# Deformable sampling and window attention on one core: offsets read from PSUM, tap weights built by rows, and a new order of the sampling slots

## Chip, cores, metric

One core of a Trainium2 chip. The time is that of the whole program in microseconds on the device; everything is float32. Before the change the median of three runs is 11564.41 us (11548.56 to 11569.23).

## What is computed

Sixteen images of 128 channels and 56 x 56 pixels go through four layers, each adding to or replacing the image:

- layer 0: group normalisation, a whitening matrix per group of 16 channels (found by power iteration over the whole batch, once, at the start), used as a 1 x 1 convolution with a residual;
- layer 1: a deformable convolution. A depthwise 3 x 3 convolution, layer norm and GELU give for each pixel, 16 groups and 9 taps two offsets and a mask logit, all by one projection with bias (432 numbers a pixel). The mask is a softmax over the 9 taps. Each tap samples the projected image bilinearly at its offset place; the weighted sum is projected and added to the image;
- layer 2: attention in 64 windows of 7 x 7 pixels and one token each, with 16 heads; then the tokens of all windows attend to each other (layer norm, GELU, queries and keys, softmax), and their weights mix the windows' pixels; a projection adds the result to the image;
- layer 3: a mask from each channel's centre of mass, ReLU, a 3 x 3 convolution over 128 channels, added.

The sampling of layer 1, as the kernel does it, is exact while all offsets are under one pixel: then bilinear sampling is a sum over the 5 x 5 neighbours of a pixel, with weights made from max(0, 1 - |d|) in either direction:

```python
samp = (v00 * (1 - wx) + v01 * wx) * (1 - wy) + (v10 * (1 - wx) + v11 * wx) * wy
return jnp.einsum('hwpc,hwp->hwc', samp, m)
```

For larger offsets there is a slow branch (`far_sample`), which is not taken with these inputs.

## The kernel before

Each engine has its own program, and they meet by semaphores. After the set-up, the samples run in a loop of 15 turns with two stages, `windows(i, i + 1)` and `sample_tiles(i + 1, i)`. In the first, the window attention of sample i (32 pairs of windows, s = 0 to 31) is laid over the preparation of sample i + 1 (`before_first`, `before_last`, `before4`, `before5`): whitening, depthwise convolution, layer norm, GELU, and for the first tile also offsets, mask and tap weights (from pair `OFF_AT` = 24 on). In the second, the deformable sampling of sample i + 1 is laid over the rest of layers 2 and 3 of sample i (`after_windows`). The first sample has its sampling alone, the last its windows and `rest` alone.

The image is cut into 112 patches (8 x 14) of 7 rows and 4 pixels, one patch a partition. A tile c (`TR` = 7 of them) is one row of all patches. For each tile the sampling does, per kernel row dy (`SHIFTS` = 5), one slot s = 5c + dy, 35 in all:

- VectorE, `multiply` (L1617 on): five neighbours of all pixels times their tap weights, 2560 elements a partition, into a ring of two buffers (`prod`);
- TensorE, `sum_taps`: adds them up in PSUM banks 3 and 4 by matmuls with the identity (L844, L846).

When the five slots of tile c are through, ScalarE copies the sum (`taps_sum`, L1184), TensorE turns it (`turn_sum`, L854, L856), ScalarE copies (`turned_sum`, L1190), TensorE projects it and adds the image (`project_out`, L862, L863), ScalarE writes the image (`sampled`, L1196) and VectorE takes statistics (`sampled_stats`, L1632).

Beside this, the weights of tile c + 1 are made. TensorE projects the 432 numbers in halves of two pixels (`project`, L677, banks 6 and 7). VectorE adds the bias and moves them to SBUF (`offsets`, L1563), takes the maximum over taps and subtracts it (`shift_mask`, L1575, L1576); ScalarE takes the exponential (`exp_mask`, L1175) and makes relu(-d), relu(d) and 1 - |d| of the offsets (`hats`, L1165 to L1170; L1168 also sums how far offsets are out of range); VectorE sums and normalises the mask (L1582, L1588), multiplies it into the y factors (`rows_by_mask`, L1595) and adds the nine products of x and y factors into the 25 weights `kw` (`by_column`, L1602 and L1608, one product of 1728 and three additions of 576 elements for each of three columns). All of `by_column` stands in the slot dy = 4, before the next tile's first product. `kw` is zeroed by GpSimd (L527).

`after_windows(i, q)` is called for two half-slots q = 2s and 2s + 1 of every slot, on each of the three engines, with its work placed by the number q:

| q | what | engine |
|---|---|---|
| 2 to 3 | layer norm and GELU of tokens | VectorE, ScalarE |
| 4 to 12 | transposes, queries and keys (L878), scores, softmax, transposes | all |
| 13 to 33 | aggregation rows (L934, two of three q) and window projections (L944, every third) | TensorE |
| the same | copies of aggregation rows (L1245) | ScalarE |
| 17 to 35 | addition of a window projection and statistics (L1796, L1799) | VectorE |
| 36 to 43 | group norm, centre of mass (L1809 to L1830), mask (L1833, L1837), ReLU (L1235) | all |
| 44 to 64 | 3 x 3 convolution, 21 steps of three matmuls (L659), three a chunk | TensorE |
| 48 to 66 | addition of a conv chunk (L1842), every third q | VectorE |

On TensorE a slot's order is: `sum_taps`, half-slot 2s, the sampling's own projections, half-slot 2s + 1.

At the end of the sampling all engines finish tile 7 (sum, turning, projection, residual, statistics), then jump back in the loop, read the flag `far` (`is_far`, `far_sample`), and begin the next windows stage: VectorE with the whitening weights (L1641), statistics and a copy of the image (L1731), TensorE with the whitening matmuls (L626). `l1_s` releases GpSimd's memsets for the windows (L533). SyncE stores windows and loads them back, loads `wqk2` once the first tap weights are built (`k_s`), loads windows as aggregation frees their buffers, and stores chunks of the result when added (`c3_s`).

## Time and profile before

| | |
|---|---|
| median of three runs | 11564.41 us |
| the profiled execution, its time / its span | 11575.8 / 11573.8 us |
| TensorE busy, share of the span | 9025.2 us, 78% |
| VectorE | 7134.2 us, 62% |
| ScalarE | 3558.1 us, 31% |
| GpSimd | 192.9 us, 2% |
| chain that ended last | PE 56%, DVE 26%, issue 10%, ACT 5%, DMA 1% |
| mean granted clock of TensorE | 0.865 of 2.4 GHz |

PE is TensorE's matmuls, PEld its weight loads, DVE VectorE, ACT ScalarE, POOL GpSimd, SP SyncE. A float32 matmul stands as two instructions. "Idle before" is time in which the engine did nothing just before the instructions of a row, and the arrow says what ended it; "issue" is time for which the profile shows no releaser. PEclk is the granted clock as a share of 2.4 GHz. A matmul's end is modelled, so distances between starts are safer than durations.

### The profile page before, as it was taken

The numbers are of one execution on the slowest core, as the hardware profiler recorded it, in microseconds if no ns is written. First come the engines' busy times: TensorE is split into PE (matmuls) and PEld (weight loads), VectorE is DVE, ScalarE is ACT, GpSimd is POOL, SyncE is SP. The second block draws the span as 40 slices with busy tenths as digits, with TensorE's granted clock in tenths as the row PEclk, the third lists the DMA queues.
The fourth block names the chain that finished last, engine by engine and source line by source line (L and its number), as shares of the span: only waits on it lengthen the run. The fifth ranks groups of instructions, "written<-read, shape, count | busy, mean of one in ns | idle before, by whom it ended". The sixth has DMA issues, their size and how long they took to land.

```text
span 11573.8 us, 287991 instructions
## 1 busy us (share of the span) xinstructions
PE 9025.2 (78%) x124926; PEld 4936.2 (43%) x124926; DVE 7134.2 (62%) x8465; ACT 3558.1 (31%) x5090; POOL 192.9 (2%) x253
## 2 busy tenths in 40 slices
PE   5558787787877878687787868778787877878777
PEld 5324344353444435344343534435353443534444
DVE  2374756657476575847657485665847566574763
ACT  0023333242333324233332433324233332423322
POOL 0000000000000000000000000000000000000000
PEclk7679898898988889898888889889898888989888
DMA  4001101011110101111011111101011010101101
GB/s 98 16 0 33 39 26 43 21 38 31 35 41 19 46 25 33 35 34 43 18 42 30 30 37 33 42 18 40 27 36 39 26 43 22 42 28 35 41 17 50
DMA packets 230321, 391.86 MB, mean 34 GB/s; under 512 B 25200, under 2 KB 166480, under 8 KB 221776
## 3 DMA queue, kind: packets, MB, share of 16 engines
q1 hardware_dynamic: 229008, 372.66, 11.3%
q8 instruction: 1030, 16.88, 0.6%
q14 instruction: 283, 2.32, 0.1%
HBM read 192.47 MB, written 130.55 MB: 28 GB/s over the span
## 4 chain that ended last, share of the span: by engine, by line
PE 56%; DVE 26%; issue 10%; ACT 5%; DMA 1%; DVEq 0%; SPq 0%; ACTq 0%; POOL 0%; POOLq 0%
PE ps L659 11%; PE ps L844 9%; PE ps L715 8%; DVE arena L1608 6%; DVE arena L1602 6%; DVE arena L1627 4%; PE ps L723 4%; PE ps L748 4%; PE ps L764 4%; PE ps L737 2%; PE ps L944 2%; PE ps L934 1%; PE ps L677 1%; PE ps L673 1%; PE ps L560 1%
## 5 line engine op out<-in xcount | busy, mean ns | idle before, releaser
L844 PE MATMUL ps<-arena,ident 64*64 64x512 f32 x5600 | 1922.0, 724 | 1307.7 <-DVE arena L1627 1307.7
L846 PE MATMUL ps<-arena,ident 48*64 48x512 f32 x5600 | 1927.0, 725 | 0.0
L1627 DVE TENSOR_TENSOR arena<-arena 112x2560 f32<-112x2560 f32 x560 | 1572.7, 2808 | 11.3 <-PE ps L846 2.8
L844 PEld LDWEIGHTS ps<-arena,ident 64*64 64x64 f32 x5600 | 520.5, 157 | 2421.5 <-issue 2413.8
L1704 DVE TENSOR_REDUCE arena<-ps 128x16 f32<-128x800 f32 x512 | 505.3, 987 | 933.7 <-PE ps L737 926.0
L715 PE MATMUL ps<-arena,wqk 128*128 128x400 f32 x2048 | 941.7, 584 | 89.2 <-DVE arena L1713 54.5
L1698 DVE COPY arena<-ps 128x400 f32<-128x400 f32 x512 | 294.4, 575 | 1062.6 <-PE ps L715 1062.6
L659 PE MATMUL ps<-vp,convw 128*128 128x448 f32 x2016 | 821.9, 551 | 24.8 <-ACT vp L1235 24.8
L659 PE MATMUL ps<-vp,dwc 128*128 128x448 f32 x2016 | 786.6, 543 | 8.3 <-ACT arena L1054 7.5
L1608 DVE TENSOR_TENSOR arena<-arena 112x576 f32<-112x576 f32 x1008 | 764.4, 758 | 34.9
L723 PE MATMUL ps<-wv,arena 128*64 128x256 f32 x4096 | 624.1, 429 | 166.9 <-ACT arena L1120 155.9
L748 PE MATMUL ps<-ident,arena 128*128 128x128 f32 x4096 | 611.8, 297 | 174.6 <-ACT arena L1054 66.3
L764 PE MATMUL ps<-arena 64*64 64x33 f32 x32768 | 652.5, 230 | 61.2 <-DVE arena L1722 35.3
L1602 DVE TENSOR_TENSOR arena<-arena 112x1728 f32<-112x1728 f32 x336 | 656.7, 1955 | 6.8
L764 PEld LDWEIGHTS ps<-arena 64*64 64x64 f32 x32768 | 587.2, 145 | 162.2 <-issue 161.0
L715 PEld LDWEIGHTS ps<-arena,wqk 128*128 128x128 f32 x2048 | 343.4, 205 | 580.6 <-issue 221.3
L1245 ACT ACTIVATE arena<-ps 128x1024 f32<-128x1024 f32 x224 | 205.5, 917 | 1239.5 <-PE ps L934 1239.5
L748 PEld LDWEIGHTS ps<-ident,arena 128*128 128x128 f32 x4096 | 485.5, 151 | 224.0 <-issue 128.0
L659 PEld LDWEIGHTS ps<-vp,convw 128*128 128x128 f32 x2016 | 368.3, 190 | 480.5 <-issue 455.6
L1114 ACT ACTIVATE arena<-arena 128x800 f32<-128x800 f32 x512 | 447.1, 873 | 389.5 <-DVE arena L1706 388.9
L737 PEld LDWEIGHTS ps<-arena 32*64 32x64 f32 x32768 | 406.7, 136 | 357.3 <-issue 348.7
L1120 ACT ACTIVATE arena<-ps 128x512 f32<-128x512 f32 x512 | 304.4, 595 | 814.0 <-PE ps L748 813.9
(280 smaller groups left out, 12386.6 us busy)
## 6 DMA issues: line engine op xcount, KB each, us to landing
windows_out<-arena SPq DMA_DIRECT2D x1024, 100.0 KB
arena<-windows_out SPq DMA_DIRECT2D x224, 256.0 KB, 3.9
arena<-windows_out SPq DMA_DIRECT2D x224, 192.0 KB, 3.3
arena<-in_wqk SPq DMA_DIRECT2D x16, 2048.0 KB, 9.0
arena<-in_x_t SPq DMA_DIRECT2D x16, 1568.0 KB, 10.4
arena<-in_x SPq DMA_DIRECT2D x16, 1568.0 KB, 7.5
arena<-arena SPq DMA_DIRECT2D x32, 784.0 KB
out_x<-xb SPq DMA_DIRECT2D x112, 224.0 KB, 2.6
```

The source lines that it names most:

```text
L659: mm = nc.tensor.matmul(ps[:, bank, 0:CH], weights[:, tap, :], vp[:, ROWS * k + dy:ROWS * k + dy + ROWS, dx:dx + W], start=(tap == 0), sto ...
L715: nc.tensor.matmul(ps[:, 5 - m % 2, 0:NWY * NTOK], wqk[:, m * C:(m + 1) * C], xwb[b % 2][:, :, 0:NTOK], start=True, stop=True).then_inc(qk ...
L723: mm = nc.tensor.matmul(ps[hh * SLOT:(hh + 1) * SLOT, 4, wi * 256:(wi + 1) * 256], xwb[b % 2][:, 2 * pr + wi, :], wv[:, hh * 256:(hh + 1) ...
L737: mm = nc.tensor.matmul(ps[wi * SLOT:(wi + 1) * SLOT, r, place * NTOK:(place + 1) * NTOK], qk[b % 2][32 * r:32 * r + 32, m, w:w + SLOT], q ...
L748: mm = nc.tensor.transpose(ps[:, 4 + q, k * C:(k + 1) * C], e_sb[u][:, 8 * q + 2 * k:8 * q + 2 * k + 2, :], ident)
L764: mm = nc.tensor.matmul(ps[wi * SLOT:(wi + 1) * SLOT, 6 + hh, (kk * 4 + r) * VD:(kk * 4 + r + 1) * VD], et[u][hh * SLOT:(hh + 1) * SLOT, a ...
L844: nc.tensor.matmul(ps[half, 3, :], ident[0:SLOT, 0:SLOT], prod[0:SLOT, ring(c, dy), dx, :], start=(s < 2), stop=(s >= TAPS - 2), skip_grou ...
L846: mm = nc.tensor.matmul(ps[half, 4, :], ident[SLOT:PT, SLOT:], prod[SLOT:PT, ring(c, dy), dx, :], start=(s < 2), stop=(s >= TAPS - 2), ski ...
L1602: ownm.step(V.tensor_tensor(tt[0:PT, :].rearrange("p (b n) -> p b n", b=3), hat[0:PT, :, 1, :], hat[0:PT, aa, 0:1, :].to_broadcast([PT, 3, ...
L1608: ins = V.tensor_tensor(k5, k5, tt[0:PT, bb * HN:(bb + 1) * HN].rearrange("p (x y n) -> p x y n", x=3, y=3), ALU.add)
L1627: V.tensor_tensor(prod[0:PT, ring(c, dy), :, :].rearrange("p k (n e) -> p k n e", e=CG), taps.to_broadcast([PT, SHIFTS, N64, CG]), for_tap ...
L1704: ownb.step(V.tensor_reduce(mxs[u].rearrange("p (r m) -> p r m", r=4), sv, AX.X, ALU.max))
```

## The change

- **Offsets and bias.** The bias goes into PSUM by a matmul over one row of ones (`project_bias`) ahead of each projection matmul. VectorE's `offsets` is gone. `shift_mask` works in halves of two pixels straight from PSUM and writes the logits; ScalarE reads the offsets from PSUM (`read_offsets`) and `exp_mask` and `hats` work in halves. A new signal `of_h` says that ScalarE has read a half; `project` waits for it beside `of_s`.
- **Tap weights by rows.** `by_row(n, c, bb)` builds what kernel row bb adds; `multiply` of slot dy waits for the rows up to dy. Rows 0 and 1 of tile c + 1 stand in the slots dy = 3 and 4 of tile c, row 2 after the first product of tile c + 1.
- **Order in a slot.** On TensorE the sampling's own work comes right after `sum_taps`, then both half-slots; the projection of the second half moves from dy = 0 to dy = 1, turning and output projection stay at dy = 0 and 1. ScalarE's sums and copies for the sampling come first, exponential and hats at dy = 0 and 2.
- **Half-slots of `after_windows`.** Tokens from 3 on, queries and keys at 10 and 12, one aggregation row in each q from 22 to 35 with the window projection ahead of it in every second q, its additions at 26 to 38, group norm and mask at 39 to 47, convolution 48 to 68, its additions 51 to 69.
- **Column sum.** The sum over image rows (L1811) is made of three additions that fold 56 rows to 7, and a reduction of these.
- **Last tile behind the jump.** The last `sum_taps` and all that follows of tile 7 moves into `last_tiles`, called by TensorE and ScalarE at the start of the loop's body, before `far_sample`; VectorE takes the last statistics in `windows`, after the whitening weights, and signals `l1_s` there.

```diff
+            def project_bias(t, bank):
+                at = slice(32 * (t % 2), 32 * (t % 2) + 1)
+                nc.tensor.matmul(ps[0:PT, bank, 0:OFFS], ones[at, :], offb_row[at, :], start=True, stop=False)
+
             def project_tile(n, c, t, bank):
-                return nc.tensor.matmul(ps[0:PT, bank, 0:OFFS], y1g[:, c, t], offw[:, :], start=True, stop=True)
+                return nc.tensor.matmul(ps[0:PT, bank, 0:OFFS], y1g[:, c, t], offw[:, :], start=False, stop=True)
...
             def project(n, c, half):
                 pe.wait_ge(y1_g.sem, y1_g.at(n, c + 1))
+                pe.wait_ge(of_h.sem, of_h.at(n, 2 * c + half))
                 pe.wait_ge(of_s.sem, of_s.at(n, 2 * c + half))
+                project_bias(0, 6)
+                project_bias(1, 7)
                 project_tile(n, c, 2 * half, 6)
                 project_tile(n, c, 2 * half + 1, 7).then_inc(of_p.sem, 1)
...
-                elif 13 <= q < 13 + 3 * WS:
-                    nb, step = (q - 13) // 3, (q - 13) % 3
-                    if step < 2:
-                        aggregate(i, 2 * nb + step)
-                    else:
-                        project_windows(i, nb)
+                elif 22 <= q < 24 + 2 * WS:
+                    if q >= 24 and q % 2 == 0:
+                        project_windows(i, (q - 24) // 2)
+                    if q < 22 + 2 * WS:
+                        aggregate(i, q - 22)
...
-                elif 44 <= q < 44 + 3 * CHUNKS:
-                    k, dy = (q - 44) // 3, (q - 44) % 3
+                elif 48 <= q < 48 + 3 * CHUNKS:
+                    k, dy = (q - 48) // 3, (q - 48) % 3
...
                         s = c * SHIFTS + dy
-                        sum_taps(n, c, dy)
-                        if i is not None:
-                            after_windows(i, 2 * s)
-                        if dy == 0:
+                        if s < TR * SHIFTS - 1:
+                            sum_taps(n, c, dy)
+                        if dy == 0 and c:
+                            turn_sum(n, c - 1)
+                        elif dy == 1:
                             if c + 1 < TR:
                                 project(n, c + 1, 1)
...
                             if c:
-                                turn_sum(n, c - 1)
-                        elif dy == 1 and c:
-                            project_out(n, c - 1)
+                                project_out(n, c - 1)
                         elif dy == 3 and c + 2 < TR:
                             project(n, c + 2, 0)
                         if i is not None:
+                            after_windows(i, 2 * s)
                             after_windows(i, 2 * s + 1)
...
+            def last_tiles(n):
+                sum_taps(n, TR - 1, SHIFTS - 1)
                 turn_sum(n, TR - 1)
                 project_out(n, TR - 1)
...
             with pe.Fori(0, N - 1) as i:
+                last_tiles(i)
                 far_sample(i)
                 windows(i, i + 1)
                 sample_tiles(i + 1, i)
```

ScalarE, the offsets:

```diff
+            def read_offsets(n, c, half):
+
+                h = hats_of(n, c, half)
+                act.wait_ge(of_s.sem, of_s.at(n, 2 * c + half + 1))
+                if c == 0:
+                    act.wait_ge(y1_g.sem, y1_g.at(n))
+                act.wait_ge(k_s.sem, k_s.at(n, 3 * c))
+                offs = ps[0:PT, off_bank(c):off_bank(c) + 2, 0:2 * P9 * G1].rearrange("p t (q g) -> p q t g", g=G1)
+                nc.scalar.activation(h[1], offs, ACT.Abs)
+                nc.scalar.activation(h[2], offs, ACT.Relu)
+                nc.scalar.activation(h[0], offs, ACT.Relu, scale=-1.0).then_inc(of_h.sem, 1)
```

VectorE:

```diff
+            def shift_mask(n, c, half):
+
+                dve.wait_ge(of_p.sem, of_p.at(n, 2 * c + half + 1))
+                dve.wait_ge(k_s.sem, k_s.at(n, 3 * c))
+                in_psum = ps[0:PT, off_bank(c):off_bank(c) + 2, 2 * P9 * G1:OFFS]
+                mx = mx1[0:PT, half * N64 // 2:(half + 1) * N64 // 2]
+                ownm.step(V.tensor_reduce(mx.rearrange("p (t g) -> p t g", t=2),
+                                          in_psum.rearrange("p t (q g) -> p t g q", g=G1), AX.X, ALU.max))
...
-            def by_column(n, c, aa):
+            def by_row(n, c, bb):
+
                 tt, hat = offsets_of(c)
-                ownm.settle()
-                ownm.step(V.tensor_tensor(tt[0:PT, :].rearrange("p (b n) -> p b n", b=3), hat[0:PT, :, 1, :],
-                                          hat[0:PT, aa, 0:1, :].to_broadcast([PT, 3, HN]), ALU.mult))
-                if aa == 0:
+                if bb:
+                    dve.wait_ge(k_s.sem, k_s.at(n, 3 * c + bb))
+                else:
+                    ownm.settle()
+                ownm.step(V.tensor_tensor(tt[0:PT, :].rearrange("p (a n) -> p a n", a=3), hat[0:PT, :, 0, :],
+                                          hat[0:PT, bb, 1:2, :].to_broadcast([PT, 3, HN]), ALU.mult))
...
-                if dy == 0:
-                    dve.wait_ge(k_s.sem, k_s.at(n, c + 1))
+                if dy < 3:
+                    dve.wait_ge(k_s.sem, k_s.at(n, 3 * c + dy + 1))
...
                         multiply(n, c, dy)
+                        if c and dy == 0:
+                            by_row(n, c, 2)
                         if i is not None:
                             after_windows(i, 2 * s)
...
+                        if ahead and dy in (0, 2):
+                            shift_mask(n, c + 1, dy // 2)
+                        if c and dy == 3:
+                            sampled_stats(ownm, n, c - 1)
...
                         if i is not None:
                             after_windows(i, 2 * s + 1)
-                sampled_stats(n, TR - 1)
-                ownm.settle()
+                        if ahead and dy == 2:
+                            sum_mask(n, c + 1)
+                            norm_mask(n, c + 1)
+                        elif ahead and dy == 3:
+                            rows_by_mask(n, c + 1)
+                            by_row(n, c + 1, 0)
+                        elif ahead and dy == 4:
+                            by_row(n, c + 1, 1)
```

## Rows read from the trace of the kernel before

**Rows 1.** Windows of sample 7: its seven tiles, then its windows stage

```profile
core 0: us, PE busy (x) PEld busy (x) DVE busy (x) ACT busy (x) POOL busy (x), PEclk, DMA share, GB/s
5331.10:5379.40 48.30, 31.47 (x210) 15.22 (x210) 37.68 (x35) 14.13 (x23) 1.43 (x1) 0.82 0.18 62
5379.40:5430.10 50.70, 39.42 (x728) 19.30 (x728) 39.64 (x34) 14.52 (x18) 1.43 (x1) 0.87 0.24 64
5430.10:5484.20 54.10, 43.40 (x920) 22.31 (x920) 40.00 (x34) 14.48 (x18) 1.43 (x1) 0.85 0.19 53
5484.20:5537.60 53.40, 35.42 (x370) 15.48 (x370) 39.23 (x38) 14.58 (x16) 1.43 (x1) 0.79 0.01 1
5537.60:5597.00 59.40, 40.91 (x164) 16.33 (x164) 54.12 (x46) 13.16 (x19) 1.43 (x1) 0.82 0.01 5
5597.00:5646.80 49.80, 45.06 (x184) 19.06 (x184) 37.00 (x30) 8.62 (x11) 0.00 (x0) 0.93 0.04 14
5646.80:5679.50 32.70, 28.40 (x131) 11.84 (x131) 16.73 (x12) 1.18 (x2) 0.00 (x0) 0.90 0.20 60
5009.60:5331.10 321.50, 280.67 (x4972) 171.22 (x4972) 169.80 (x250) 138.68 (x205) 3.92 (x10) 0.90 0.12 32
```

**Rows 2.** Groups of VectorE, 5331 to 5680 us: count, busy us, mean ns, idle before

```profile
L1627 DVE TENSOR_TENSOR arena<-arena 112x2560 f32<-112x2560 f32 x35 | 98.3, 2809 | 0.5
L1608 DVE TENSOR_TENSOR arena<-arena 112x576 f32<-112x576 f32 x54 | 41.0, 758 | 1.9
L1602 DVE TENSOR_TENSOR arena<-arena 112x1728 f32<-112x1728 f32 x18 | 35.2, 1956 | 0.4
L1563 DVE TENSOR_TENSOR arena<-ps,offb_row 112x864 f32<-112x864 f32 x12 | 12.6, 1052 | 10.0 <-PE ps L677 10.0
L1595 DVE TENSOR_TENSOR arena<-arena 112x1728 f32<-112x1728 f32 x6 | 11.7, 1958 | 16.1 <-ACT arena L1170 16.0
L1582 DVE TENSOR_REDUCE softmax_sum<-arena 112x64 f32<-112x576 f32 x6 | 6.9, 1142 | 7.1 <-ACT arena L1175 7.1
...
L1811 DVE TENSOR_REDUCE arena<-vp 128x56 f32<-128x3136 f32 x1 | 5.6, 5586 | 0.0
L1842 DVE SCALAR_TENSOR_TENSOR xb<-ps,cols,xb 128x448 f32<-128x448 f32 x7 | 4.8, 681 | 19.4 <-PE ps L659 19.4
```

**Rows 3.** The same, ScalarE: its copy of aggregated rows out of PSUM

```profile
L1245 ACT ACTIVATE arena<-ps 128x1024 f32<-128x1024 f32 x7 | 7.2, 1024 | 51.2 <-PE ps L934 51.2
```

**Rows 4.** The same, TensorE: window projection, aggregation, second queries and keys

```profile
L944 PE MATMUL ps<-arena,wout 128*128 128x448 f32 x56 | 23.2, 558 | 0.9 <-ACT arena L1245 0.9
L934 PE MATMUL ps<-arena 64*32 64x64 f32 x1568 | 20.8, 229 | 1.5 <-ACT arena L1245 1.3 <-issue 0.2
...
L878 PE MATMUL ps<-arena 128*128 128x64 f32 x64 | 7.6, 276 | 0.6 <-ACT arena L1209 0.6
```

**Rows 5.** Order of time, TensorE: start us, us, line, [idle before]

```profile
5586.85 0.64 PE L844 MATMUL ps<-arena,ident 64*64 64x512 f32 x1
...
5589.58 4.78 PE L659 MATMUL ps<-vp,convw 128*128 128x448 f32 x12
5600.01 1.08 PE L844 MATMUL ps<-arena,ident 64*64 64x512 f32 x1 [5.65 <-DVE arena L1627]
...
5605.32 3.03 PE L659 MATMUL ps<-vp,convw 128*128 128x448 f32 x6
5608.19 1.61 PE L677 MATMUL ps<-offw,arena 128*112 128x432 f32 x4
5609.64 0.33 PE L854 MATMUL ps<-stack,arena 128*128 128x64 f32 x2
...
5611.36 2.49 PE L659 MATMUL ps<-vp,convw 128*128 128x448 f32 x6
```

**Rows 6.** Order of time, VectorE, from the last residual to the image copy

```profile
5690.62 0.63 DVE L1632 BATCH_NORM_STATS2 mvs<-xa 128x6 f32<-128x448 f32 x1 [11.23 <-ACT xa L1196]
5697.25 0.35 DVE L1641 SCALAR_TENSOR_TENSOR w0s<-w,r,ident 128x128 f32<-128x128 f32 x1 [6.00 <-issue]
...
5699.52 1.79 DVE L1731 COPY xb<-xa 128x3136 f32<-128x3136 f32 x1 [1.41 <-issue]
```

237 lines of the change are left out of this document (112 added, 125 removed).

## The prediction

> **What bounds the kernel now.** I read the sampling stage tile by tile first (busy time per stretch), then the costliest lines of VectorE there with what each waited for, then the order of time of TensorE and VectorE. One sample repeats fifteen times: about 321 us of windows and 348.4 us of sampling with the previous sample's ending laid into it (the seven tiles of [rows 1] summed), then some 20 us until the next window stage moves. No engine is full in the sampling: in the third tile TensorE is busy 43.4 and VectorE 40.0 of 54.1 us, in the fourth 35.4 and 39.2 of 53.4 [rows 1]. The two take turns. VectorE waits 16.0 us for ScalarE's hats, 7.1 for its exponential, 10.0 for the offset projection and 19.4 for conv results [rows 2]; TensorE waits while VectorE builds tap weights, 13 us in one block (three products at 1956 ns and nine additions at 758 ns [rows 2]). After an idle of 5.65 us the granted clock is at its lower level, 1.2 GHz: the next tap sum takes 5.3 us (5600.01 to 5605.32) where one at 2.4 GHz takes 2.7 (5586.85 to 5589.58) [rows 5]. So what counts is who stands behind whom in each of the 35 slots. I wrote out, slot by slot and, when each engine gets to its next piece, with durations from rows 2 to 5. For the last tile of before this gives its end within 1 us of the 32.7 that the trace has.
>
> **Durations used.** A product row is 2.8 us; a tap sum 2.7 at the higher clock, 5.3 as the first one after an idle like that of 5.65; a projection half (two tiles) 1.5 (5608.19 to 5609.64); turning a sum 1.7, and an output projection about as much; a conv step 2.4; a window projection 23.2/7 = 3.3; an aggregation row 20.8/14 = 1.5, with ScalarE's copy of 0.8 to 1.0 before the next may start; the second layer's query-key half 7.6/2 = 3.8 [rows 3, 4, 5].
>
> **Offsets and bias from PSUM.** VectorE loses two additions of 1052 ns a tile and does its maximum and subtraction in two halves from PSUM. Whole, they cost 1142 and 758 ns in SBUF [rows 2]; halves of them 0.57 and 0.38 if time goes by elements, all of it twice if it doesn't. I take 1.1 for a pair (near the halves, as all lines here scale with size): 1.8 us saved per tile, at worst 1.9 lost. ScalarE reads 576 elements three times per half, 0.6 each by the 1.0 ns per element of its PSUM copy [rows 3], and the hats no longer hold VectorE up (most of the 16.0 us goes). What is new is on TensorE: two bias matmuls with each two projection matmuls, of the same 432 columns. No row shows a contraction over one row; at zero they are free, at the row of the projection they add 1.5 us per half at 2.4 GHz, about 3 at 1.2. I take 1.5, since the columns are the same. They stand behind the waits, directly ahead of the projection for which VectorE waits, and TensorE releases the bank only when ScalarE has read it. In the windows stage two slots get this chain: bias 1.5 to 1.9, three ScalarE reads 1.8 before that engine's own copies, against an addition and a whole maximum and subtraction taken off VectorE. Bounds 0 and +7.4 us per sample; I take +5, since that stage has TensorE busy 280.7 of 321.5 us and little cover [rows 1].
>
> **Tap weights by rows.** The same twelve instructions, in three pieces of 4.4 us: one before the last product of the tile, one after it, one after the next tile's first. The products then come at most some 10 us apart instead of 16. Nothing is saved but waiting.
>
> **The slots.** Lengths of the tiles, before [rows 1] and by my ledger:
>
> | tile | before | after | what decides |
> |---|---|---|---|
> | 1 | 48.3 | 37.6 | hats no longer waited for, 1.8 of VectorE gone, less beside it |
> | 2 | 50.7 | 48.7 | exponential queued on ScalarE behind the query-key copies |
> | 3 | 54.1 | 47.8 | no 13 us block |
> | 4 | 53.4 | 60.2 | TensorE full: a projected row and two aggregation rows in each slot |
> | 5 | 59.4 | 59.7 | VectorE full; -1.8 of the 5.6 us of the column sum [rows 2], waits for the normalised image |
> | 6, 7 to the last sum | 82.5 | 100.1 | conv |
>
> Tile 2: TensorE does sum, projection with bias, output projection and then the 3.8 us of queries and keys; ScalarE waits for that in its half-slot 13 and stands before its own exponential, so VectorE waits some 7 us. Tile 4: a slot costs TensorE 2.7 + 3.3 + 1.5 + 1.2 and about 1.2 for the copy between, 9.9 us, and up to 5 more with a projection; the eight slots 11 to 18 make 90 us. VectorE's work there is smaller. Tiles 6 and 7: conv steps move from half-slots 44 to 64 to 48 to 68. Four steps, 9.6 us, leave tile 5, where VectorE is the bound and they are hidden, for the end, where TensorE is. And the addition of a conv chunk now comes one half-slot after its last step instead of two. In slot 28 VectorE waits for it, and has then 0.7 + 2.0 + 4.4 + 2.8 us before the next product is there, while TensorE has one step of 2.4 left: idle 7.5 us, then a slow sum. Work alone makes 80 us, this idle and its clock 10, work left over from tile 5 about 5, and TensorE's own jump 3 (half of VectorE's 6.00 below; bounds 0 and 6). Sum of the tiles: 354.1 against 348.4, **+5.7 us**.
>
> **Last tile behind the jump.** Before, VectorE's statistics start at 5690.62, then 6.00 us pass in jump and far check (idle put down to issue), and the copy of the image starts at 5699.52 [rows 6]. After, VectorE jumps as soon as its last product is out, under the sum, the turning and the projection, which take 11 us (idle 11.23 [rows 6]). What is late next is the residual itself: statistics, aggregation and copy, some 2.5 us after it instead of 8.9: **-6.4**. TensorE's jump is not hidden, since conv ends just before it; it is in the ledger above. On SyncE nothing moves but the window loads, which follow the aggregation, and the last store, still 15 us ahead of the copy that waits for it; GpSimd's memsets are released with the statistics and take about 1 us.
> The Trainium skill, Advanced Engine Details and Errata, section Control Flow Timing, gives a compare-and-branch about 108 ns. By that the jump would have nothing to hide. The trace disagrees with it: 6.00 us in one place.
>
> **Sum.** Fifteen times (5.7 - 6.4 + 5) = +4.3, or +65 us. The first sample, sampled with nothing beside it, gains the 1.8 and loses the bias in its wait: 0 to +3 us for each of six tiles, +6 taken. The rest after the last sample -2. In all +69, on 11575.8 us for the profiled execution (span 11573.8): 11645. The median of the runs, 11564.4, is 11 lower, so **11634 us**, +0.6%. About 0.2%, 23 us, is what a measurement of this kernel can tell from no change; that is 1.5 us per sample, and a ledger of 35 slots is not good to 10. So the sign is not sure.
>
> **Rivals.**
> *A, interleaving wins (faster).* Place: tiles 6 and 7. If VectorE's wait in slot 28 meets a TensorE that is still behind, nobody idles. For it: TensorE's lag from tile 5 is only estimated. Against it: VectorE already waits 19.4 us for conv with two half-slots of slack [rows 2]. Without idle, slow sum and exposed jump the end is 12.5 us shorter, the sample 8.2 faster: 15 x -8.2 + 4 = -119, 11445 us. It decides from a lag of about 7 us on.
> *B, the bias costs at the lower clock.* Place: the wait of the second mask half for the projection in tiles 1, 2, 3 and 5. There TensorE comes from idles near the 5.65 us of [rows 5]; if sum and projection both run at 1.2 GHz, 2.7 and 3 us more are waited for, of which I count 3 in four tiles: +12 per sample, 11813 us. For it: granted clock 0.79 to 0.87 in those tiles [rows 1]. Against: idles get shorter.
> *C, the jump gives nothing.* If what stands as 6.00 us of issue is spent after the residual again (code fetched late), the 6.4 stay: +96, 11730 us. By the figure of the Trainium skill's Advanced Engine Details and Errata it would be this too, less TensorE's 3 us a sample: 11685. The change would then not do what it says.
> *D, it all cancels*: +-23 us.
>
> **How the numbers follow.** Forecast (slower by 0.2 to 1.5%) 0.40; A 0.34; B 0.10; C 0.05; D 0.11. I give A that much since it needs only 6 us per sample, less than the ledger is good for. Faster by over 0.2%: 0.34; within: 0.11; slower: 0.55. The range takes in A, with the bias at nothing added (15 x 4 = 60 less, rarely both), and most of B: 11420 to 11800. The slower case alone: 11590 to 11800.
>
> **What would show it.** Tile lengths as in the table: the first below 40 us, tiles 6 and 7 together above 95, TensorE idle over 5 us before the product of slot 29, and no idle of VectorE put down to hats. The offset line's matmuls doubled at the same duration each. VectorE's copy of the image within 3 us of the last residual. The windows stage near 326 us. Wrong: tiles 6 and 7 under 90 us (then A), tiles 1 to 3 no shorter than before (then B), issue idle still 6 us after the residual (then C).

## The result, and the profile after

The changed kernel takes 11695.06 us (median of 4 runs, 11683.54 to 11706.54) where the kernel before took 11566.82 beside it on the same chip: ratio 1.0111, 95% interval 1.0097 to 1.0124. It is 128 us slower. The profiled execution has a span of 11698.5 us against 11573.8.

Stages are measured in the trace between starts of VectorE's products and starts of its copy of the image. "To the copy" is counted from the end of the last product and is the mean of samples 1 to 14; sampling and windows are means of 15 samples; tiles are medians of these 15.

| us | tiles 1 to 7 | sampling | to the copy | windows | first sample |
|---|---|---|---|---|---|
| before | 48.6 50.7 54.0 53.4 60.3 48.7 32.1 | 347.4 | 18.8 | 317.5 | 258.4 |
| after | 35.5 48.4 46.3 67.0 56.6 54.8 37.2 | 347.3 | 17.8 | 326.6 | 258.6 |

So the sampling as a whole is as long as before, with tiles that differ by up to 14 us, and all of the loss lies in the windows stage: 15 times 9.1 is 137 us, of which the shorter way to the copy gives 14 back.

The page's first part and the head of its chain of waits, after:

```profile
PE 9445.9 (81%) x125822; PEld 5089.0 (44%) x125822; DVE 6878.1 (59%) x8513; ACT 3645.6 (31%) x5874; POOL 206.1 (2%) x254
...
PE 62%; DVE 20%; issue 10%; ACT 6%; DMA 1%; DVEq 0%; POOL 0%; SPq 0%; ACTq 0%; POOLq 0%
```

VectorE has 256 us less to do than before, TensorE 421 more. The chain has moved from VectorE (26% to 20%) to TensorE (56% to 62%).

Windows of sample 7, its tiles and its windows stage, to be laid beside [rows 1]:

```profile
core 0: us, PE busy (x) PEld busy (x) DVE busy (x) ACT busy (x) POOL busy (x), PEclk, DMA share, GB/s
5385.90:5421.20 35.30, 27.53 (x126) 8.73 (x126) 31.28 (x32) 12.64 (x22) 1.43 (x1) 0.81 0.19 69
5421.20:5477.30 56.10, 43.39 (x232) 23.46 (x232) 36.24 (x32) 13.44 (x30) 1.43 (x1) 0.73 0.09 22
5477.30:5523.00 45.70, 38.80 (x828) 20.43 (x830) 35.55 (x32) 14.49 (x23) 1.43 (x1) 0.93 0.22 57
5523.00:5590.00 67.00, 55.60 (x1082) 27.99 (x1076) 39.79 (x40) 18.64 (x29) 1.43 (x1) 0.92 0.16 43
5590.00:5646.50 56.50, 34.65 (x134) 12.13 (x136) 50.73 (x54) 16.15 (x26) 1.43 (x1) 0.66 0.00 1
5646.50:5701.50 55.00, 45.99 (x190) 19.55 (x188) 34.88 (x30) 9.38 (x18) 0.00 (x0) 0.90 0.03 13
5701.50:5738.80 37.30, 35.95 (x157) 15.62 (x154) 20.82 (x17) 2.26 (x4) 0.00 (x0) 0.98 0.18 63
...
5054.40:5385.90 331.50, 288.72 (x4979) 174.48 (x4977) 167.49 (x249) 137.76 (x211) 5.05 (x7) 0.88 0.12 31
```

In the fourth tile TensorE is busy 55.6 us of 67.0, where it was 35.4 of 53.4. (The second tile of this sample is the only long one of the 15; their median is 48.4.)

VectorE's groups in the same sampling, beside [rows 2]:

```profile
L1628 DVE TENSOR_TENSOR arena<-arena 112x1728 f32<-112x1728 f32 x6 | 11.7, 1956 | 0.1
L1615 DVE TENSOR_REDUCE softmax_sum<-arena 112x64 f32<-112x576 f32 x6 | 6.8, 1138 | 17.4 <-ACT arena L1208 17.4
L1607 DVE TENSOR_TENSOR arena<-ps,softmax_max 112x288 f32<-112x288 f32 x12 | 5.5, 458 | 0.4
L1605 DVE TENSOR_REDUCE softmax_max<-ps 112x32 f32<-112x288 f32 x12 | 5.4, 453 | 17.8 <-PE ps L685 17.7
...
L1881 DVE SCALAR_TENSOR_TENSOR xb<-ps,cols,xb 128x448 f32<-128x448 f32 x6 | 4.1, 684 | 35.4 <-PE ps L663 35.4
```

The 16.0 us of waiting for the hats are gone (L1628). In their place VectorE waits 10 us more for the exponential (L1615), 8 more for the projection (L1605) and 16 more for conv (L1881). A pair of maximum and subtraction from PSUM costs 0.91 us.

TensorE's groups there:

```profile
L685 PE MATMUL ps<-offw,arena 128*112 128x432 f32 x48 | 23.5, 617 | 0.0
...
L682 PE MATMUL ps<-offb_row,ones 1*112 1x432 f32 x48 | 13.4, 639 | 3.0 <-DVE arena L1755 3.0
```

An instruction of the bias contracts over one row and lasts as long as the projection's over 128 (639 and 617 ns in the mean). But its 48 instructions keep TensorE busy for 13.4 us, and the projection's 48 for 23.5: the two bias matmuls of a half, one with row 0 and one with row 32 of `ones`, run side by side. One half in TensorE's order of time:

```profile
5397.65 0.98 PE L682 MATMUL ps<-offb_row,ones 1*112 1x432 f32 x4
5398.56 1.70 PE L685 MATMUL ps<-offw,arena 128*112 128x432 f32 x4
```

In each of the 180 halves of the samplings the two start within 0.05 us of each other, and the projection starts 0.91 us later (median). In the windows stage they stand apart, and each takes 0.90 us ahead of its projection.

The slot that the prediction singled out: VectorE's order of time in tile 6, then TensorE's (start us, us, line, idle before).

```profile
5687.68 0.68 DVE L1881 SCALAR_TENSOR_TENSOR xb<-ps,cols,xb 128x448 f32<-128x448 f32 x1 [4.89 <-PE ps L663]
5688.28 1.95 DVE L1628 TENSOR_TENSOR arena<-arena 112x1728 f32<-112x1728 f32 x1
5690.27 1.96 DVE L1639 TENSOR_TENSOR arena<-arena 112x1728 f32<-112x1728 f32 x1
5692.26 2.35 DVE L1645 TENSOR_TENSOR arena<-arena 112x576 f32<-112x576 f32 x3
5694.52 2.82 DVE L1662 TENSOR_TENSOR arena<-arena 112x2560 f32<-112x2560 f32 x1
```

```profile
5685.12 4.78 PE L663 MATMUL ps<-vp,convw 128*128 128x448 f32 x12
...
5697.49 1.08 PE L857 MATMUL ps<-arena,ident 64*64 64x512 f32 x1 [7.59 <-DVE arena L1662]
```

VectorE waits for the conv step of half-slot 56; then come mask times hats, the first row of tap weights and the product, and TensorE, whose next step takes 2.4 us, is idle for 7.59 us and comes back at 1.2 GHz (1.08 us a matmul instead of 0.61).

The end of the sampling, VectorE, beside [rows 6]:

```profile
5744.50 0.68 DVE L1881 SCALAR_TENSOR_TENSOR xb<-ps,cols,xb 128x448 f32<-128x448 f32 x1 [5.75 <-PE ps L663]
5751.30 0.35 DVE L1676 SCALAR_TENSOR_TENSOR w0s<-w,r,ident 128x128 f32<-128x128 f32 x1 [6.12 <-issue]
5755.20 0.63 DVE L1667 BATCH_NORM_STATS2 mvs<-xa 128x6 f32<-128x448 f32 x1 [3.55 <-ACT xa L1229]
...
5756.58 2.21 DVE L1767 COPY xb<-xa 128x3136 f32<-128x3136 f32 x1
```

The 6.12 us of jump and far check now lie ahead of the residual, and the copy starts 1.4 us after the statistics (8.9 before).

The windows stage from its 26th pair of windows on: windows of one pair each, first of the kernel after, then of the kernel before.

```profile
5316.00:5325.30 9.30, 9.11 (x156) 4.65 (x155) 4.82 (x9) 2.57 (x4) 0.00 (x0) 1.00 0.08 24
5325.30:5340.60 15.30, 13.30 (x156) 7.06 (x156) 5.10 (x9) 6.14 (x12) 0.00 (x0) 0.69 0.05 14
5340.60:5352.50 11.90, 9.58 (x149) 6.17 (x150) 4.20 (x6) 5.77 (x11) 1.44 (x1) 0.54 0.06 19
```

```profile
5273.80:5281.20 7.40, 7.12 (x152) 4.11 (x151) 4.94 (x7) 2.57 (x4) 0.00 (x0) 1.00 0.11 32
5281.20:5288.80 7.60, 7.28 (x152) 4.27 (x152) 4.97 (x8) 2.57 (x4) 0.02 (x1) 1.00 0.10 29
5288.80:5296.10 7.30, 6.43 (x155) 4.56 (x156) 5.71 (x9) 2.57 (x4) 1.42 (x1) 1.00 0.10 30
```

Three pairs that took 22.3 us take 36.5, and the granted clock falls from 1.00 to 0.69 and 0.54. TensorE's order of time shows where it begins, in the second of them:

```profile
5316.88 1.14 PE L774 MATMUL ps<-arena 64*64 64x33 f32 x64
...
5324.22 0.89 PE L747 MATMUL ps<-arena 32*64 32x50 f32 x64
5327.27 1.55 PE L758 MATMUL ps<-ident,arena 128*128 128x128 f32 x8 [2.16 <-ACT arena L1196]
5328.76 1.93 PE L774 MATMUL ps<-arena 64*64 64x33 f32 x64
```

TensorE stands 2.16 us behind ScalarE, which reads offsets from PSUM (L1194 to L1196) before it copies anything for the windows. From there on the same 64 matmuls take 1.93 us instead of 1.14. The next such wait (1.63 us) falls into the low stretch. In the mean of the 15 samples the three pairs take 35.3 us instead of 21.9; 3.0 of this come back in the last pair but one of the stage (5.7 us instead of 8.7).

### The profile page after: what moved, and what is told of

It reads as the page before. It is cut to its first block, busy times and chain, and to the rows that moved or that the text cites. A ratio compares the mean times of both kernels' runs of the same rounds, so it can differ in the third digit from the quotient of the medians.

```text
span 11698.5 us, 291312 instructions
## 1 busy us (share of the span) xinstructions
PE 9445.9 (81%) x125822; PEld 5089.0 (44%) x125822; DVE 6878.1 (59%) x8513; ACT 3645.6 (31%) x5874; POOL 206.1 (2%) x254
## 4 chain that ended last, share of the span: by engine, by line
PE 62%; DVE 20%; issue 10%; ACT 6%; DMA 1%; DVEq 0%; POOL 0%; SPq 0%; ACTq 0%; POOLq 0%
PE ps L663 12%; PE ps L857 9%; PE ps L725 8%; DVE arena L1662 5%; PE ps L733 4%; PE ps L758 4%; PE ps L774 4%; DVE arena L1639 3%; PE ps L956 3%; PE ps L946 3%; DVE arena L1645 3%; PE ps L685 2%; PE ps L747 2%; PE ps L682 1%; DVE arena L1628 1%
## 5 line engine op out<-in xcount | busy, mean ns | idle before, releaser
L857 PE MATMUL ps<-arena,ident 64*64 64x512 f32 x5600 | 2005.3, 751 | 1010.1 <-DVE arena L1662 976.4
L859 PE MATMUL ps<-arena,ident 48*64 48x512 f32 x5600 | 2013.2, 753 | 0.0
L725 PE MATMUL ps<-arena,wqk 128*128 128x400 f32 x2048 | 962.6, 595 | 100.2 <-DVE arena L1746 52.7
L774 PE MATMUL ps<-arena 64*64 64x33 f32 x32768 | 677.4, 234 | 94.0 <-issue 53.8
L663 PEld LDWEIGHTS ps<-vp,dwc 128*128 128x128 f32 x2016 | 371.8, 189 | 397.1 <-issue 335.1
L747 PE MATMUL ps<-arena 32*64 32x50 f32 x32768 | 468.0, 232 | 86.1 <-DVE arena L1739 38.3
```

The source lines that it names most:

```text
L663: mm = nc.tensor.matmul(ps[:, bank, 0:CH], weights[:, tap, :], vp[:, ROWS * k + dy:ROWS * k + dy + ROWS, dx:dx + W], start=(tap == 0), sto ...
L725: nc.tensor.matmul(ps[:, 5 - m % 2, 0:NWY * NTOK], wqk[:, m * C:(m + 1) * C], xwb[b % 2][:, :, 0:NTOK], start=True, stop=True).then_inc(qk ...
L747: mm = nc.tensor.matmul(ps[wi * SLOT:(wi + 1) * SLOT, r, place * NTOK:(place + 1) * NTOK], qk[b % 2][32 * r:32 * r + 32, m, w:w + SLOT], q ...
L774: mm = nc.tensor.matmul(ps[wi * SLOT:(wi + 1) * SLOT, 6 + hh, (kk * 4 + r) * VD:(kk * 4 + r + 1) * VD], et[u][hh * SLOT:(hh + 1) * SLOT, a ...
L857: nc.tensor.matmul(ps[half, 3, :], ident[0:SLOT, 0:SLOT], prod[0:SLOT, ring(c, dy), dx, :], start=(s < 2), stop=(s >= TAPS - 2), skip_grou ...
L859: mm = nc.tensor.matmul(ps[half, 4, :], ident[SLOT:PT, SLOT:], prod[SLOT:PT, ring(c, dy), dx, :], start=(s < 2), stop=(s >= TAPS - 2), ski ...
```

## The experiments

All times are medians beside runs of the kernel before on the same chip (11563 to 11566 us).

**The first tile alone.** Three kernels on top of the kernel after. `first_moved`: the first tile's offsets are added to the bias and moved to SBUF by VectorE again, and ScalarE reads them there; the other tiles stay as changed. `first_moved_bias`: the same, but the bias stays with TensorE. `no_bias`: the first matmul of each pair is dropped. And `bias_112_rows`: the contraction over 112 rows of 1/112.

```diff
 before4, before5 (first_moved only)
-    project_bias(0, 4)
 exp_mask, hats (first tile)
+    dve: om_first = ps[4:6] + offb_row    # first_moved_bias: a copy
-    act: hats read ps[4:6]
+    act: hats read om_first
 no_bias
-    nc.tensor.matmul(ps[..], ones[at, :], offb_row[at, :], start=True, stop=False)
 bias_112_rows
-    at = slice(32 * (t % 2), 32 * (t % 2) + 1)
+    at = slice(0, PT)
```

> The changed kernel, but the offsets of the first tile (the one made in the windows stage) go as before: no bias matmul there, VectorE adds the bias and moves each half to SBUF, and TensorE waits for that alone; ScalarE makes the hats from SBUF two pairs later. Theory W (the chain bias, projection, VectorE, three reads by ScalarE ahead of TensorE's next transposes, and the lower clock after it, cost the windows stage its 9 us): the stage falls from 326.6 to about 318 us, time 11695 - 15 x 9 = 11560. Theory B (it is TensorE's extra bias work that costs): two pairs lose 1.8 us each, 11640.

> As first_moved, but the bias matmuls stay in the first tile and VectorE only copies. W: what is left of the loss is the bias itself, 3.6 us a sample: windows stage 321 to 322 us, time 11615. B: next to nothing is gained, 11680 to 11695.

> The changed kernel without the bias matmuls (the bias of offsets and mask is left out of the computation). If the bias were all on the path: 3.6 us in the windows stage and 12 halves x 1.5 = 18 in the sampling, 15 x 21.6 = 324 less, 11370. By my slot ledger only about half of the sampling's is waited for, and the clock fall in the windows stage stays as long as TensorE waits for ScalarE: 15 x 12 less, 11515.

> The changed kernel with the bias matmul contracted over 112 rows of 1/112 instead of one row of 1 (same result, same columns). Theory C (the lower clock in pairs 26 and 27 comes from matmuls that use one row of the array): pairs 26 and 27 come back to about 11 and 8 us, -6 us a sample, 11605. W (the clock falls since TensorE stands idle for ScalarE's reads): no change, 11695 within 20.

| us | time, ratio (95%) | sampling | windows | first sample |
|---|---|---|---|---|
| first_moved | 11569.1, 1.0007 (0.9989 to 1.0025) | 348.2 | 317.3 | 256.6 |
| first_moved_bias | 11686.1, 1.0089 (1.0062 to 1.0117) | 350.3 | 321.9 | 274.5 |
| no_bias | 11534.7, 0.9978 (0.9964 to 0.9991) | 343.8 | 319.7 | 244.4 |
| bias_112_rows | 11714.1, 1.0120 (1.0098 to 1.0142) | 352.7 | 322.8 | 250.4 |

`first_moved` gives 126 of the 128 us back (its ten runs spread from 11533 to 11624) and the windows stage is as long as before, with the clock at 1.00 through the same pairs:

```profile
5278.40:5285.70 7.30, 7.15 (x152) 4.14 (x152) 4.89 (x7) 2.57 (x4) 0.00 (x0) 1.00 0.10 30
5285.70:5293.30 7.60, 7.27 (x152) 4.27 (x152) 4.97 (x8) 2.57 (x4) 0.00 (x0) 1.00 0.10 29
5293.30:5300.90 7.60, 6.70 (x160) 4.66 (x161) 5.97 (x11) 3.01 (x5) 1.44 (x1) 1.00 0.11 31
```

So the loss in the windows stage is the first tile's new path. Of its 9.1 us the bias matmuls alone bring 4.6 (321.9 against 317.3), as theory W had it for `first_moved_bias`. Without them, but with ScalarE's reads, 2.4 are left (319.7 against 317.3). The parts aren't additive: in `no_bias` TensorE has the same 2.16 us wait for L1196, but of the three pairs only one runs at a lower clock (7.5, 12.4 and 8.3 us at 0.98, 0.72 and 1.00). Why the clock then comes back a pair earlier stays open.

The total of `first_moved_bias` is that of its rival all the same, 117 us above `first_moved`. Only 69 of them are in the windows stages (15 times 4.6). The other 31 in the samplings and 18 in the first sample's sampling lie where the two kernels have the same code: in the first sample tiles 2 to 6 take some 44.3 us each, where `first_moved` and the kernel after have 38.0 to 41.0. So stages behind an edit can settle into another pattern of waits and clock, and a difference of this size in them isn't by itself the price of the edit. What decides between the patterns was not found.

`no_bias` came to 11535 where 11515 had been expected, by other parts: 6.9 us less in each windows stage, 3.5 in each sampling and 14.2 in the first sample. With all its parts the bias costs 160 us.

`bias_112_rows` bears out neither theory. It makes the second and third pair shorter (12.6 and 9.7 us instead of 14.5 and 11.4 in the mean), the windows stage 3.8 and the first sample 8.2, and the granted clock of whole executions is 0.873 to 0.876 where the kernel after has 0.864 to 0.867. But the sampling is 5.4 us longer. The edit changes two things: with all 112 rows in use the two bias matmuls of a half no longer run side by side.

```profile
5405.82 1.71 PE L682 MATMUL ps<-offb_row,ones 112*112 112x432 f32 x4
5407.36 1.62 PE L685 MATMUL ps<-offw,arena 128*112 128x432 f32 x4
```

They take 1.54 us until the projection starts instead of 0.91, 0.63 more in each of 12 halves. So the run doesn't separate the rows of a matmul from its time, and whether the one row has a part in the lower clock stays open.

**One part at a time on the kernel before.** `jump_only` has only the last tile behind the jump; `jump_rows` has tap weights by rows besides.

```diff
 jump_only
-    sampled_stats(n, TR - 1)              # end of sample_tiles
+    last_tiles(i); far_sample(i)          # TensorE, ScalarE, head of the loop
+    sampled_stats(ownb, i, TR - 1)        # VectorE, in windows, behind whitening
 jump_rows
-    dy == 4: by_column(n, c + 1, 0..2)
+    dy == 3: by_row(n, c + 1, 0)    dy == 4: by_row(n, c + 1, 1)
+    dy == 0, behind multiply: by_row(n, c, 2)
```

> The kernel before, with one part of the change alone: the last tile's sum, turning, projection and statistics stand behind the jump. Theory J (the jump and its far check cost VectorE some 6 us in the open, and the move hides them): the time from the start of the last tap sum to VectorE's copy of the image falls from 20.0 to 12 to 13 us, 15 times 7 to 8 us, so 11445 to 11465 against 11563, ratio 0.990 to 0.992, and tiles 1 to 7 and the windows stage stay as they were. Rival (the code after the jump is late whatever stands before it, or TensorE's own jump is exposed instead): 11540 to 11565.

> The kernel just described, with one part more: tap weights by rows, row 0 at the end of the fourth slot of a tile, row 1 in the fifth, row 2 behind the next tile's first product, in the place of nine additions in one block. Theory R (the 13 us block is what TensorE waits for): tiles 1 to 3 each 2 to 4 us shorter, tiles 4 to 7 within 2 us, so 5 to 8 us a sample, 75 to 120 us below the kernel with the jump alone, some 11350. Rival (TensorE stands at products just as long, only in more pieces, and row 2 stands ahead of the next tile's mask): within 30 us of the kernel with the jump alone.

| us | time, ratio (95%) | tiles 1 to 7 | sampling | to the copy | first sample |
|---|---|---|---|---|---|
| jump_only | 11509.8, 0.9951 (0.9934 to 0.9967) | 48.8 50.9 52.7 52.8 60.5 48.7 32.1 | 346.5 | 18.4 | 258.3 |
| jump_rows | 11219.3, 0.9696 (0.9679 to 0.9712) | 43.9 51.9 49.9 47.8 56.3 44.8 30.9 | 325.6 | 18.0 | 238.1 |

Rows are worth 291 us: 20.9 in each sampling and 20.2 in the first sample, with 2.2 given back in each windows stage; that is more than twice what I had expected. TensorE's tap sums in one sampling, `jump_only` and then `jump_rows`:

```profile
L844 PE MATMUL ps<-arena,ident 64*64 64x512 f32 x340 | 116.9, 730 | 76.8 <-DVE arena L1639 76.8
```

```profile
L844 PE MATMUL ps<-arena,ident 64*64 64x512 f32 x340 | 116.6, 719 | 48.7 <-DVE arena L1642 44.6 <-ACT arena L1191 4.1
```

The same sums wait 44.6 us for products instead of 76.8. The kernel after has these rows too. Its sampling is 347.3 all the same, so something else in the change costs 20 us a sample.

The jump alone fell between theory and rival: 56 us, and not where the theory had put it. The time to the copy fell only from 18.8 to 18.4; the rest is 1.6 us in each windows stage and 0.9 in each sampling. TensorE's order of time at the end of its sampling:

```profile
5667.73 1.08 PE L844 MATMUL ps<-arena,ident 64*64 64x512 f32 x1 [4.92 <-issue]
```

The last product ends at 5664.06. The sum starts 3.7 us later (3.2 to 3.7 in all samples) and its matmuls take 1.08 us, as in the slow sums above: what VectorE's jump had cost, TensorE's now does.

**The order and spacing of the slots.** On the kernel after: `late_add` has conv additions two half-slots behind the step instead of one. `old_slots` puts all half-slots back as before. `old_slots_between` besides puts TensorE's first half-slot back ahead of sampling's own projections.

```diff
 late_add
-    elif 51 <= q < 51 + 3 * CHUNKS and (q - 51) % 3 == 0:
+    elif q == 69 or 52 <= q < 52 + 3 * (CHUNKS - 1) and (q - 52) % 3 == 0:
 old_slots (TensorE; the others alike)
-    elif 22 <= q < 24 + 2 * WS:  aggregate(i, q - 22) ...
+    elif 13 <= q < 13 + 3 * WS:  aggregate in two of three ...
-    elif 48 <= q < 48 + 3 * CHUNKS:
+    elif 44 <= q < 44 + 3 * CHUNKS:
 old_slots_between (TensorE)
     sum_taps(n, c, dy)
+    after_windows(i, 2 * s)
     turn_sum / project / project_out
-    after_windows(i, 2 * s)
     after_windows(i, 2 * s + 1)
```

> The kernel after, with the addition of each conv chunk two half-slots behind its last conv step instead of one (the last chunk still one behind). Theory L, the step of the prediction (VectorE waits in slot 28 for the conv step, TensorE then idles 7.5 us and sums at the lower clock): tiles 6 and 7 together 5 to 8 us shorter, the time 11575 to 11620. Rival (TensorE is still behind from tile 5 and has conv steps to do whenever VectorE waits, so nobody idles): within 20 us of 11695.

> The kernel after, with the previous sample's ending in the half-slots that the kernel before had (aggregation two rows in three half-slots from 13 on, conv from 44 on, its additions two half-slots behind). Theory S (one aggregation row in each slot fills TensorE in tile 4, and conv in tiles 6 and 7 ends late): tile 4 falls from 67 to 55 us, tiles 6 and 7 from 92 to 81, tiles 1 and 2 gain some 10 of it back, the sampling is 8 to 12 us shorter, the time 11515 to 11575. Rival (only where the work stands moves, the sum of work on the two engines doesn't): sampling within 3 us of 347.3, the time 11650 to 11740. The windows stage stays at 326 us by both.

> The kernel with the old half-slots (11452 us), and on TensorE the first half-slot's work of the previous sample put back between the tap sum and sampling's own work (projection, turning), as the kernel before had it. Theory O (with sampling's own work first, the window projection comes later, and VectorE stands 9.2 us in tile 4 at the addition that waits for it, where the kernel with jump and rows has 2.7): that wait falls to 3 to 4 us, tile 4 from 56.5 to 50 us, the sampling 5 to 8 us shorter, the time 11330 to 11380. Rival (the wait goes to the offset projection instead, which now stands behind the previous sample's work): the sampling within 3 us of 335.6, the time 11410 to 11490.

| us | time, ratio (95%) | tiles 1 to 7 | sampling | to the copy | windows |
|---|---|---|---|---|---|
| late_add | 11497.9, 0.9934 (0.9917 to 0.9950) | 35.4 49.1 46.0 66.5 56.6 47.1 32.1 | 332.7 | 18.4 | 328.2 |
| old_slots | 11451.8, 0.9896 (0.9879 to 0.9913) | 40.6 53.8 53.0 56.5 52.4 45.4 32.4 | 335.6 | 12.3 | 327.9 |
| old_slots_between | 11322.5, 0.9790 (0.9773 to 0.9806) | 41.1 51.5 49.4 53.5 52.4 45.8 32.6 | 327.2 | 11.1 | 328.6 |

One number in `late_add` is worth 197 us. Tile 6 in its windows view:

```profile
5587.70:5634.50 46.80, 45.96 (x197) 19.62 (x194) 34.88 (x31) 10.35 (x20) 0.00 (x0) 0.99 0.04 15
```

TensorE is busy 45.96 of 46.80 us, at a clock of 0.99 (45.99 of 55.00 at 0.90 in the kernel after): the same work without the idle of 7.59 and its slow sum. Tiles 6 and 7 are 12.8 us shorter, twice what I had expected, and the time is below the expected 11575 to 11620. With `old_slots`, tile 4 is 10.5 us shorter and tiles 1 to 3 together 17.2 longer, and its sampling is 2.9 us longer than that of `late_add`: full aggregation slots move time between tiles and lose none. Its gain over `late_add`, 46 us, is at the end, 12.3 us to the copy instead of 18.4, which theory S hadn't seen.

VectorE's wait for the window projection in tile 4, `old_slots` and then `old_slots_between`:

```profile
L1832 DVE SCALAR_TENSOR_TENSOR xb<-ps,cols,xb 128x448 f32<-128x448 f32 x2 | 1.4, 684 | 9.2 <-PE ps L957 9.2
```

```profile
L1833 DVE SCALAR_TENSOR_TENSOR xb<-ps,cols,xb 128x448 f32<-128x448 f32 x2 | 1.4, 684 | 4.4 <-PE ps L957 4.4
...
L1606 DVE TENSOR_REDUCE softmax_max<-ps 112x32 f32<-112x288 f32 x2 | 0.9, 458 | 5.5 <-PE ps L685 5.5
```

The wait falls by 4.8 us, a part of it goes to the offset projection (5.5 where it was 2.6), and the sampling gets 8.4 us shorter, a little more than theory O had (11330 to 11380). Sampling's own work first costs 129 us with the old half-slots; on the new ones this was not tried.

**TensorE's jump.** In `old_slots` the last sum starts with the last product (0.15 us after its end), in `jump_only` and `jump_rows` 3 us and more behind it, with the same instructions ahead of the jump. What differs is the load of the next image: it is issued 12.9 us before the last product's end in `old_slots` and 7.3 us before in the other two, since SyncE waits for the far flag, and TensorE turns that flag's sum ahead of the slot's conv step in `old_slots` and behind it in the other two. `early_flag` is `jump_rows` with the flag one slot earlier; `early_flag_tree` has the column sum by halvings besides.

```diff
-    if c == TR - 1 and dy == 1:   # TensorE turns near
+    if c == TR - 1 and dy == 0:
-    if not ahead and dy == 2:     # VectorE makes the flag
+    if not ahead and dy == 1:
```

> The kernel with jump and rows (11219 us), and the far flag made one slot earlier, so that SyncE issues the next image's load (1568 KB) about 15 us ahead of the last product's end instead of 7.4. Theory F (the code behind TensorE's jump is fetched over the same DMA engines and stands behind that load): TensorE's last tap sum, which starts 3.0 to 3.7 us after the last product, starts within 0.5 us of it; the sum runs at 2.4 GHz; VectorE's next instruction comes 3 us after its last product instead of 6; last product to copy 12 to 13.5 us instead of 17.9; 15 times 5, so 11130 to 11160 us. Rival (the jump costs TensorE 4 to 5 us by where its code lies): 17.5 to 18 us to the copy and 11200 to 11230.

> The same with one part more of the change: the column sum of the normalised image by three halvings and a sum of 7 rows instead of one sum of 56. Theory: VectorE bounds tile 5, which gets 3.5 to 4.2 us shorter (the kernel with the old half-slots has 52.4 there, this one's parent 56.3) and nothing else moves: 55 to 60 us below its parent, so 11070 to 11105 by theory F, 11145 to 11170 by its rival. Rival for the sum: the saving turns into a wait in tile 6, less than 25 us in all.

| us | time, ratio (95%) | to the copy | sampling | windows |
|---|---|---|---|---|
| early_flag | 11139.6, 0.9636 (0.9618 to 0.9654) | 11.0 | 325.6 | 316.8 |
| early_flag_tree | 11059.0, 0.9568 (0.9552 to 0.9584) | 12.0 | 323.7 | 315.4 |

Windows and DMA queues of `jump_only` around its jump, with the last column but one the DMA share:

```profile
5655.00:5664.00 9.00, 7.81 (x46) 2.48 (x42) 7.01 (x6) 0.00 (x0) 0.00 (x0) 1.00 0.68 207
...
q8 instruction: 2, 0.03, 0.8%
q14 instruction: 4, 0.03, 0.6%
```

The same of `early_flag`, with TensorE's first sum behind its jump and VectorE's first instruction there:

```profile
5453.00:5461.00 8.00, 6.55 (x39) 2.08 (x32) 3.94 (x3) 0.00 (x0) 0.00 (x0) 1.00 0.10 34
...
5460.99 0.61 PE L844 MATMUL ps<-arena,ident 64*64 64x512 f32 x1 [1.45 <-DVE arena L1642]
...
5463.82 0.35 DVE L1656 SCALAR_TENSOR_TENSOR w0s<-w,r,ident 128x128 f32<-128x128 f32 x1 [3.02 <-issue]
```

Instructions come over the same DMA engines as data: the trace has packets on two instruction queues at the moment of the jump. Their packets can be followed one by one. The trace doesn't say whose they are; by their times queue 8 brings TensorE's code (16 KB a packet) and queue 14 VectorE's (8 KB). Times are from the last product's end, samples 1 to 14; the last product starts 2.8 us before it:

| us | DMA engines full (sample 7) | packet of queue 8 | TensorE's sum | first packet of queue 14 | VectorE's next |
|---|---|---|---|---|---|
| jump_rows | -6 to 1 | 0.3 to 1.0 | 3.0 to 3.7 | 0.1 to 0.7 | 5.8 to 6.4 |
| early_flag | -15 to -9 | -3.0 to -2.4 | 0.15 to 0.3 | -2.7 | 2.7 to 3.2 |

The two kernels differ in the flag's slot alone. In `early_flag` VectorE's first packet starts with its last product; in `jump_rows` it starts 3.2 us later, when the load leaves the engines, and all that follows is later by as much: the sum stands 1.8 us behind the end of its packet (1.78 to 1.87 in `jump_rows` and `jump_only`), and VectorE's next instruction 5.5 to 5.9 us behind its first packet, with three packets one after the other, in both. So the fetch of the code stands behind the load. `jump_only` has two such packets on VectorE instead of three, and its idle is 4.8 us instead of 6.0.

With the load out of the way TensorE's jump isn't visible, VectorE's idle is 3.0, and the copy comes 7.0 us earlier. The Trainium skill, Runtime: NRT & Kernel Launch, section Instruction fetch mechanics, says that a taken branch to code outside the small window an engine holds forces a DMA fetch before execution goes on; this case's trace agrees, with these numbers. The edit also moves the flag itself, but tile 7 stays at 30.9 us, so nothing else was waiting for it.

By the medians the earlier flag gave 80 us and the column sum 81, where 55 to 60 had been expected for the latter. The split is uncertain: the profiled executions of the three kernels give 117 and 38 (their spans are 11225.5, 11108.3 and 11070.0 us; the four runs of `early_flag` spread from 11110 to 11148). What the column sum itself saves is smaller still: its four instructions take 4.2 us instead of 5.6, and tile 5 gets 1.3 us shorter instead of the expected 3.5 to 4.2. Together the two parts are worth 160 us, and this version is 507 us faster than the kernel before and 636 faster than the one after.

**What is left of the bias.**

> The kernel with the old half-slots (11452 us), and the offset bias left out of the computation. It tells how much of what is left of the change's cost (232 us above the kernel with jump and rows) is the bias matmuls and how much the maximum, subtraction and ScalarE reads by halves from PSUM. If it is the bias: first sample 14 us, windows stage 7 us and the sampling 6 to 10 us shorter, so 11190 to 11250. If it is the rest: the first sample still 14, but windows and sampling together only some 7 us a sample, as in the kernel without bias on the new slots, so 11310 to 11350.

11353.3 us, 0.9823 (0.9798 to 0.9848), 99 less than `old_slots`: windows 321.7 instead of 327.9, first sample 244.0 instead of 258.6, but the sampling 337.2 instead of 335.6, so nothing there. That is at the upper end of the second expectation (the rest, and not the bias): inside loaded slots the bias matmuls hide. As in `no_bias` the bias is left out of the computation.

**The sum.** Two chains meet. From before down: jump 56, rows 291, load ahead of the jump 80, column sum 81, to 11059. From after down: half-slots 243 (of which spacing 197), TensorE's order 129, to 11322. Between 11322 and 11059 stand 263 us for offsets and bias from PSUM with what belongs to them. This last number is by subtraction; its stages are 13.2 us in each windows stage (198), 21.7 in the first sample and 3.5 in each sampling (52). So jump, rows and column sum take off 427 us (unrounded), and half-slots, TensorE's order and offsets from PSUM add 635. Of the 208 between them, 80 are the earlier load, which the kernel after has without an edit of the flag, by TensorE's order in a slot (9.9 us before the last product's end); 128 are the result. Such a sum holds for this order of the parts; another order could give each a different share.

## Why the prediction was right, and where

- **The sign and the size** came out: 11634 predicted, 11695 measured, inside both ranges. The forecast's own case held, not a rival. With 0.34 given to faster and a sum of +4.3 us a sample from terms that weren't good to 10, the sign was in part luck.
- **Sampling and end.** The step said +5.7 and -6.4. Counted as there, up to the last sum, the sampling went from 347.6 to 352.9 (the sum starts 5.6 us after the product): +5.4. From the sum to the copy: 18.6 to 12.2, -6.4 in the mean of samples 1 to 14. Part of that was luck. The terms named for tiles 6 and 7 (80, 10, 5 and 3) add up to 98 and not to the table's 100.1; 97.6 came. And TensorE's jump, put at 3 us, costs nothing, since the sum stands behind conv until 5744.39 and starts at once.
- **The table of tiles.** 35.5, 48.4, 46.3, 67.0, 56.6 and 97.6 to the last sum, against 37.6, 48.7, 47.8, 60.2, 59.7 and 100.1. Only the fourth is off by more than 3.1: its slots of sample 7 take 9.2 to 21.7 us, not 10 to 15, since VectorE waits for window projections (22.0 us in the sampling, 13.7 before). By `old_slots_between` TensorE's own order made that worse, a cost that I didn't write down at all.
- **Slot 28.** "Idle 7.5 us, then a slow sum": 7.59 us and 1.08 us a matmul. `late_add` confirms it by taking it away: 12.8 us in tiles 6 and 7, about what rival A would have had (12.5, with TensorE's jump in it). Rival A failed on its condition, a TensorE still behind.
- **The windows stage** is the mis-sized term: +5 taken, 9.1 measured, outside my upper bound of 7.4. The bound counted matmuls and reads. It left out that TensorE's wait for ScalarE's reads comes with a lower clock for the window work behind it. The difference, 15 times 4.1, is 61 us, as much as the gap between 11634 and 11695. "Near 326 us" came (326.6) by luck: it was sample 7's 321.5 plus 5, and the mean before is 317.5.
- **Tap weights by rows**, "nothing is saved but waiting": right in kind, but waiting was the price. 32 us of TensorE's 76.8 a sample went with it on the kernel before. My ledger had that inside the tiles and nowhere as a term, so that the text reads as if rows were minor. They are the best part of the change.
- **The first sample** (+6 taken, 0.2 measured) hides two terms of 20: rows -20.2, offsets and bias +21.7. I had only 1.8 us of VectorE's work saved per tile. (By the trace it is 2.2: a pair costs 0.91 us, not 1.1. The whole maximum and subtraction, L1575 and L1576, do take 1142 and 758 ns, but [rows 2] shows other lines of the same length.) The 21.7 is a difference of two kernels whose waits can fall into other patterns; the bias matmuls alone are 14.2 there.
- **Bias.** 1.5 us a half was mis-sized for the sampling: "since the columns are the same" holds for each instruction, but two run side by side, and the half costs 0.91 us. In the windows stage it is 1.8, as said there (1.5 to 1.9). Rival B, the lower clock in tiles 1 to 3, did not come: without bias the sampling is only 3.5 us shorter.
- **The jump** (rival C): it gives something only if the fetch is not behind the image load. In the kernel after, conv runs on beside it and covers it; on the kernel before, the same edit leaves VectorE an idle of 4.8 us and gives TensorE one of 4.92. I had asked what hides TensorE's jump, but not what makes it long.

## What to carry to other kernels

Where two engines take turns, list the parts of a change and time each alone: here one part was worth 291 us and was buried under two others, and a single half-slot number was worth 197. A consumer placed one half-slot behind its producer stalled both engines here, and two were enough; try that number first. Before moving work behind a loop's jump, look at what the DMA engines do at that moment, and let large loads go well ahead of it; and where a new short read is put in front of an engine's copies, price the clock of whoever waits for it, not only the wait.
